# Two chains for the two layer norms, the store of y behind the moves of k, and a first turn whose k is turned on TensorE

## The chip, the cores and the metric

The kernel runs on one core of one Trainium2 chip. The metric is the device time of one execution in microseconds (us); less is better. Engines are named as the profile names them: PE is TensorE, DVE is VectorE, ACT is ScalarE, POOL is GpSimd, SP is SyncE, which here only issues DMAs.

## What is computed

One transformer block on x of shape (16, 512, 256), float32. An attention with positive random features, a residual and a layer norm, then a three-layer MLP whose weights are signs, a residual and a second layer norm:

```python
x = layernorm(x + attention(x))       # 16 heads of 16, 64 features a head, causal sums in chunks of 128
h = relu(s0 * (concat[x, -x] @ sign(k0))) * 2
h = relu(s1 * (h @ sign(k1))) * 2
x = layernorm(x + s2 * (h @ sign(k2)))
```

In a chunk of 128 tokens the attention needs, for each pair of heads, the features of k with tokens on the partitions (for the running state, k^T v) as well as with features on the partitions (for the scores). The features come out in the second form; turning them into the first is one of the things that the change touches.

## The kernel before, in words

There are 16 sequences, and each engine runs a program of its own that is written out by hand; semaphores hold them together. One turn of the program, `sequence(f, a, following)`, does the attention of sequence a and the MLP of sequence f = a - 1, woven into each other, and turns the input of the sequence that follows. The first turn, `sequence(None, 0, 1)`, has no MLP; 14 turns follow in a hardware loop, one more stands behind it, and `end` does the last MLP alone, in two halves.

In a turn of the loop PE projects q, k, v (L1150), turns the normed attention output of f (L1160), does the MLP's first layer (L1176) and second layer (L1192, `hidden1`), with the four groups of attention features (L1221, `project_group`) in between, then four chunks of scores (L1239), causal sums (L1259, L1264) and state updates (L1276, `add_state`), the output projection (L1286) and the MLP's third layer (L1204, `mlp_out`). PSUM has a ring of four banks for the attention and a ring of two, `fring`, for the MLP: `hidden1(m)` may write bank m % 2 when DVE has read `hidden1(m - 2)` out of it (L771, function `hidden` on DVE, which follows ACT's reading in L518).

Per feature group DVE reads two of four blocks out of PSUM (L985), clips them (L990) and clips the results of ACT's exponentials (L994). The features of k are in groups 0 and 1.

The features of k are turned in two steps: DMAs move blocks of 32 (`move_k`, L334, four DMAs a call), 32 of them issued by SP (`move`, first the 16 of chunk 0) and 16 by ACT, and DVE transposes inside the blocks (L844, `turn_k`) into `kf`. The first turn does this as well. ACT also copies the running state (L624) and, in the first turn, makes the MLP's weights out of the signs (L554, three or four pieces in each chunk).

Both layer norms need a scale per token, made on DVE by `layernorm_scales` (L908 to L935, a chain of 14 small instructions, nearly each waiting for the one before). At the end of a loop turn one such chain makes the scales of both norms at once, eight columns wide: that of the attention output of a, which ACT applies at the start of the next turn (L542, `layernorm_out`), and that of y, the output of f. POOL applies the latter in the next turn in four instructions (`finish`, L492 and L495), after it has made the unit vectors and kept the residual (L481). Then SP stores y, ahead of loading the next x and of the moves of k: `store(i, ...)`, `load(i + 3, ...)`, `move(i + 2)`, `load_blocks(i + 4)`. The y buffer is free for the next turn's `residual2` (L897) when the store has landed.

Of the kernel before, what the change touches and what calls it, by code (L numbers as in the profile page):

```python
# [26 lines left out]
ACT = mybir.ActivationFunctionType  # L27
AX_X = mybir.AxisListType.X

P = 128  # L30
# [91 lines left out]

V_FIRST, V_LOOP, V_LAST = 34, 38, 38
P_STEPS = 2 * 3 * 4
# [19 lines left out]
def build(nc, x, wqkv, bqkv, wout, bout, omega, nodes, weights, k0, k1, k2, s0, s1, s2, out):  # L144
# [7 lines left out]
    with ctx:  # L152
# [124 lines left out]
        xln_ready = sem("xln_ready")  # L277
        ln_scaled = sem("ln_scaled")
        y_centred = sem("y_centred")
        y_ready = sem("y_ready")  # L280
# [14 lines left out]
        def f_full(eng, n, seq):  # L295
            eng.wait_ge(f_filled[n % F_RING], seq * F_TURNS + (n // F_RING + 1))

# [44 lines left out]
        def _(sp):  # L342
# [57 lines left out]
            load(1, 1)  # L400
            move(0)
            load_blocks(2)
# [5 lines left out]
            with sp.Fori(0, B - 4) as i:  # L408
                store(i, i * 2 + 2)
                load(i + 3, (i + 2) + 1)  # L410
                move(i + 2)
                sp.wait_ge(x_turned, (i + 1) * KT + KT)
                load_blocks(i + 4)
            store(B - 4, (B - 4) * 2 + 2)
            load(B - 1, B - 1)
            move(B - 2)
            store(B - 3, (B - 3) * 2 + 2)
            move(B - 1)
            store(B - 2, (B - 2) * 2 + 2)
# [9 lines left out]
        def _(pool):  # L429
# [55 lines left out]
            def finish(f, scales):  # L485

                pool.wait_ge(ln_scaled, scales)
                for some in range(2):
                    part = slice(some * TT // 2, (some + 1) * TT // 2)
                    mean, scale = (each.unsqueeze(2).to_broadcast([P, TT // 2, EMBED])  # L490
                                   for each in (mv[:, 0, 0, part], rs[:, 1, 0, part]))
                    nc.gpsimd.tensor_tensor(y[:, part, :], y[:, part, :], mean, ALU.subtract  # L492
                                            ).then_inc(y_centred, 1)
                    pool.wait_ge(y_centred, f * 2 + some + 1)
                    nc.gpsimd.tensor_tensor(y[:, part, :], y[:, part, :], scale, ALU.mult).then_inc(y_ready, 1)  # L495
# [8 lines left out]
            with pool.Fori(0, B - 2) as i:  # L504
                unit_vectors(i + 2, i * P_STEPS + 3 * P_STEPS // 2)
                keep(i + 2)
                finish(i, i + 2)
            finish(B - 2, B + 2)


        @block.scalar
        def _(act):
# [32 lines left out]
            def mlp_weights(some):  # L545
# [3 lines left out]
                for layer, k in some:  # L549
# [9 lines left out]
                    ins.then_inc(w_ready, 1)  # L559

            def sequence(f, a, following):
                if f is not None:
                    act.wait_ge(ln_scaled, f + 1)
                    layernorm_out(f)
                if a is not None:
# [41 lines left out]
                if f is not None:  # L607
                    hidden(5, f)
                else:
                    copy_in(following)  # L610

                act.wait_ge(feat_ready, a * 8 + 4)
                act.wait_ge(feat_exp, a * 2 * PAIRS + 8)
                move_k(act, 1, 2)
                for c in range(TT):
                    if f is not None and c in (0, 2):
                        hidden(6 + c // 2, f)
                    if c == 0:
                        move_k(act, 1, 3)
                    if a is not None and c < TT - 1:  # L620
                        act.wait_ge(s_filled, a * (TT - 1) + c + 1)
                        for hl in range(2):
                            part = slice(FD * hl, FD * (hl + 1))
                            act.activation(  # L624
                                state[part, :, hl, :], s_ps[part, 0:PAIRS * 2 * HD].rearrange(
                                    "p (g c) -> p g c", g=PAIRS), ACT.Copy).then_inc(s_copied, 1)
                    if c == 0:
                        move_k(act, 2, 2)
                        move_k(act, 2, 3)
                    if f is None:  # L630
                        mlp_weights((tuple((1, k) for k in range(3)),
                                     tuple((1, k) for k in range(3, 6)),
                                     ((1, 6), (1, 7), (2, 0)),
                                     ((2, 1), (0, 0), (0, 1)))[c])

            def end(f):

                def rows(part):
                    act.wait_ge(ln_scaled, f + 1 + part)
                    for t in range(2 * part, 2 * part + 2):  # L640

                        n = F_L2 + t
                        act.wait_ge(f_drained[n % F_RING], 1 + (f - 1) * F_TURNS + n // F_RING + 1)
                        layernorm_out(f, (t,))

# [17 lines left out]
                def last_row(part):  # L663
                    t = 2 * part + 1
                    act.wait_ge(ln_scaled, f + 4 + part)
                    act.activation(y[:, t, :], y[:, t, :], ACT.Identity, bias=rs[:, 2, 0, t:t + 1],
                                   scale=rs[:, 1, 0, t:t + 1]).then_inc(last_by_act, 1)

                rows(0)
                turned(0)  # L670
                first(0, range(HT // 2))
                rows(1)
                first(0, range(HT // 2, HT))
# [17 lines left out]
        def _(dve):  # L691
# [149 lines left out]
            def turn_k(c, a):  # L841
                dve.wait_ge(k_moved[c], a * 256 + 256)
                for half in range(2):
                    nc.vector.transpose(  # L844
                        kf[:, c, 4 * half:4 * half + 4, :].rearrange("p g f -> p (g f)"),
                        k_blocks[:, c, 4 * half:4 * half + 4, :, :].rearrange("p g f i -> p (g f i)")
                        ).then_inc(kf_made, 1)
# [45 lines left out]
            def residual2(t, f, steps):  # L893

                n = F_L2 + t
                f_full(dve, n, f)
                stt(y[:, t, :], fring[n % F_RING][:, 0:EMBED], col(FINAL), xln[:, t, :], ALU.mult, ALU.add  # L897
                    ).then_inc(f_drained[n % F_RING], 1)
                dve.wait_ge(f_drained[n % F_RING], 1 + f * F_TURNS + n // F_RING + 1)
                steps.mark(nc.vector.bn_stats(stats[:, 0, t, :], y[:, t, :]))  # L900
# [36 lines left out]
            def sequence(f, a, following, base, total):  # L937
# [40 lines left out]
                if f is not None:  # L978
                    hidden(1, f)
                for g, (half, w) in enumerate(GROUPS):  # L980
                    if a is not None:
# [18 lines left out]
                if a is not None:  # L1000
                    for half in range(2):
                        mask(0, half, a)
                    turn_k(0, a)
                if f is not None:

                    hidden(5, f)
                for c in range(TT):
                    if a is not None:
                        if c < TT - 1:
# [5 lines left out]
                            if f is None:  # L1015
                                divide(c, a, steps)
                                mask(c + 1, 1, a)
                                if c < TT - 2:
                                    turn_k(c + 1, a)
                            else:  # L1020
# [18 lines left out]
                if f is not None:  # L1039
# [3 lines left out]
                    residual2(1, f, steps)  # L1043
                residual(TT - 1, a, steps)
                if f is not None:
                    residual2(2, f, steps)
                    residual2(3, f, steps)
                if more:
                    layernorm_scales(slice(int(f is None), 2), steps).then_inc(ln_scaled, 1)
                steps.close()  # L1050

            def end(f, base):
# [30 lines left out]
                def last_row(part):  # L1083
                    t = 2 * part
                    some = slice(2 * part, 2 * part + 2)
                    layernorm_scales(slice(0, 1), steps, some).then_inc(ln_scaled, 1)
                    dve.wait_ge(ln_scaled, f + 4 + part)
                    ts(y[:, t, :], y[:, t, :], mv[:, 0, 0, t:t + 1], rs[:, 1, 0, t:t + 1],
# [7 lines left out]

                layernorm_scales(slice(0, 1), steps).then_inc(ln_scaled, 1)
                second(0, range(HT))
# [12 lines left out]
            nc.vector.memset(col(SPARE + 1), 0.0).then_inc(f_drained[1], 1)  # L1111
            nc.vector.memset(col(SPARE + 2), 0.0).then_inc(stored, 16)
            feature_constants()
            dve.wait_ge(bqkv_loaded, 16)
# [9 lines left out]
        def _(pe):  # L1124
# [5 lines left out]
            def f_bank_free(n, seq):  # L1130
                pe.wait_ge(f_drained[n % F_RING], 1 + seq * F_TURNS + n // F_RING)

# [3 lines left out]
            def f_taken(n, seq):  # L1136
                pe.wait_ge(f_drained[n % F_RING], 1 + seq * F_TURNS + n // F_RING + 1)

# [87 lines left out]
            def scores(c, half, a):  # L1226

                for j in range(4):
# [5 lines left out]
                    for odd in range(2):  # L1234
# [6 lines left out]
                        if j == 3:  # L1241
                            ins.then_inc(ring_filled[n % RING], 1)

            def causal_sum(c, half, a):

# [22 lines left out]

            def add_state(c, a):
                pe.wait_ge(kf_made, a * (TT - 1) * 2 + 2 * (c + 1))  # L1270
                if c:
# [23 lines left out]
            def sequence(f, a, following):  # L1295
# [30 lines left out]

                for c in range(TT):
                    if f is not None:

# [4 lines left out]
                    if a is not None:  # L1334
# [3 lines left out]
                        elif f is None:  # L1338
# [3 lines left out]
                            causal_sum(c, 1, a)  # L1342
                            add_state(c, a)
                            scores(c + 1, 1, a)
# [115 lines left out]
```

## Time and profile before

| what | value |
|---|---|
| median of 3 runs | 1338.93 us (1338.68 to 1341.0) |
| the profiled execution's own time | 1338.06 us |
| its span, first to last instruction | 1336.3 us |
| PE busy | 1293.7 us, 97% of the span |
| DVE, ACT, POOL busy | 1057.0, 540.8, 279.9 us (79%, 40%, 21%) |
| granted TensorE clock, mean | 0.989 of full |
| chain that ended last | PE 87%, DVE 4%, DMA 2%, ACT 2%, SP's queue 2% |
| first turn, until PE turns the first normed output | 0 to 88.2 us |
| one turn of the loop | 79.8 to 80.6 us |
| last turn and end | from 1209.6 us |

The table is read from the top: the span is nearly all of the time, and PE is busy nearly all of it, so an instruction elsewhere matters only where PE stands still for it. The chain that ended last follows the end of the program back from wait to wait; the shares that are not PE's are the places where PE waited.

### The profile page before, as it was taken

Reading aid. Unit: us, or ns where it says so; the run is one execution under the profiler, and the core shown is the slowest. Engines: PE = TensorE matmul, PEld = TensorE weight load, DVE = VectorE, ACT = ScalarE, POOL = GpSimd, SP = SyncE. Lnnn points to the kernel's source line nnn. Section 1 sums busy time; section 2 is a strip of 40 time slices with the busy share of each in tenths; the row PEclk is TensorE's granted clock in tenths of the full one; section 3 lists DMA queues with packets and bytes.
Section 4 is the critical chain, followed back from the end, with each engine's and each line's share of the span. In section 5 each row is a group of like instructions: output and inputs, shape, how many; then the busy total and the mean of one; then the engine's idle time right before and its main releaser. Section 6 shows DMA issues by size and latency. Waiting matters only on the chain.

```text
span 1336.3 us, 35855 instructions
## 1 busy us (share of the span) xinstructions
PE 1293.7 (97%) x13872; PEld 845.7 (63%) x13872; DVE 1057.0 (79%) x2388; ACT 540.8 (40%) x937; POOL 279.9 (21%) x526
## 2 busy tenths in 40 slices
PE   5799999999999999999999999999999999999987
PEld 3565757567575665757567575665757567575677
DVE  5887878878787887878878787887878778787884
ACT  2665152352614435152352615435162352615431
POOL 3021050401405022050401305022050401405010
PEclk8799999999999999999999999999999999999999
DMA  4402214041230403214041231403213040220300
GB/s 126 72 10 47 36 37 60 2 80 18 50 48 31 66 2 64 35 37 60 2 80 18 52 46 33 65 2 65 33 39 58 2 82 16 51 31 16 49 2 32
DMA packets 291533, 55.38 MB, mean 41 GB/s; under 512 B 272696, under 2 KB 291000, under 8 KB 291384
## 3 DMA queue, kind: packets, MB, share of 16 engines
q1 hardware_dynamic: 221752, 44.61, 17.1%
q10 hardware_dynamic: 69632, 8.40, 4.4%
q8 instruction: 139, 2.28, 0.7%
q14 instruction: 10, 0.08, 0.0%
HBM read 19.40 MB, written 8.39 MB: 21 GB/s over the span
## 4 chain that ended last, share of the span: by engine, by line
PE 87%; DVE 4%; DMA 2%; ACT 2%; SPq 2%; issue 1%; ACTq 0%; DVEq 0%
PE fring L1192 27%; PE ring L1150 12%; PE ring L1239 8%; PE fring L1204 7%; PE ring L1221 5%; PE ring L1286 5%; PE o_ps L1259 4%; PE fring L1176 4%; PE s_ps L1276 4%; PE o_ps L1264 3%; DMA k_blocks<-feat 2%; PE ring L1401 2%; PE o_ps L1176 2%; PE s_ps L1176 2%; SPq L334 2%
## 5 line engine op out<-in xcount | busy, mean ns | idle before, releaser
L1192 PE MATMUL fring<-h,w 128*128 128x512 f16 x1920 | 434.9, 379 | 0.0
L1192 PEld LDWEIGHTS fring<-h,w 128*128 128x128 f16 x1920 | 180.4, 98 | 215.0
L461 POOL TENSOR_TENSOR rn_t<-rn 128x64 f32<-128x64 f32 x93 | 27.2, 292 | 921.2 <-DVE ssq L808 916.3
L854 DVE TENSOR_TENSOR xn<-ring,causal 128x512 f32<-128x512 f32 x256 | 159.1, 682 | 58.5 <-PE ring L1239 58.5
L518 ACT ACTIVATE h<-fring 128x512 f16<-128x512 f32 x180 | 106.8, 593 | 201.5 <-PE fring L1192 185.3
L1150 PE MATMUL ring<-wqkv_sb,xT 128*128 128x512 f32 (+1 forms) x512 | 175.4, 493 | 3.8 <-DMA wqkv_sb<-in_Wqkv 1.9
L771 DVE SCALAR_TENSOR_TENSOR h<-fring,h 128x512 f16<-128x512 f32 x180 | 120.6, 683 | 41.2 <-ACT h L518 39.5
L985 DVE TENSOR_SCALAR feat<-ring,cst 128x512 f32<-128x512 f32 x128 | 97.8, 805 | 66.9 <-PE ring L1221 66.9
L1150 PEld LDWEIGHTS ring<-wqkv_sb,xT 128*128 128x128 f32 x512 | 94.8, 192 | 75.2 <-issue 66.8
L542 ACT ACTIVATE xln<-xres,rs 128x256 f32<-128x256 f32 x64 | 33.3, 589 | 251.7 <-DVE rs L935 251.7
L1239 PE MATMUL ring<-feat 64*128 64x128 f32 x2048 | 133.6, 280 | 0.9 <-DVE feat L994 0.9
L1239 PEld LDWEIGHTS ring<-feat 64*128 64x128 f32 x2048 | 120.6, 189 | 10.6 <-issue 7.0
L591 ACT ACTIVATE feat<-ring,cst 128x512 f32<-128x512 f32 x128 | 92.5, 773 | 55.2 <-PE ring L1221 55.2
L1204 PE MATMUL fring<-w,h 128*128 128x256 f16 x960 | 112.3, 273 | 0.7 <-DVE y L897 0.7
L1204 PEld LDWEIGHTS fring<-w,h 128*128 128x128 f16 x960 | 93.9, 98 | 17.3 <-DVE y L897 1.0
L624 ACT ACTIVATE state<-s_ps 64x256 f32<-64x256 f32 x96 | 36.2, 378 | 166.4 <-PE s_ps L1276 150.1
L1259 PE MATMUL o_ps<-xn,v 128*32 128x128 f32 x2048 | 96.3, 277 | 3.8 <-ACT state L624 3.6
L1221 PE MATMUL ring<-xnb,om 32*128 32x128 f32 x2048 | 80.8, 293 | 13.1 <-DVE xnb L833 10.3
L1221 PEld LDWEIGHTS ring<-xnb,om 32*128 32x128 f32 x2048 | 67.8, 194 | 40.3 <-issue 36.1
L604 ACT ACTIVATE feat<-feat,cst 128x512 f32<-128x512 f32 x128 | 85.1, 718 | 0.0
L596 ACT ACTIVATE feat<-feat,cst 128x512 f32<-128x512 f32 x128 | 85.0, 716 | 0.0
L1264 PE MATMUL o_ps<-feat,state 128*32 128x128 f32 x1536 | 77.7, 274 | 0.0
(143 smaller groups left out, 1726.7 us busy)
## 6 DMA issues: line engine op xcount, KB each, us to landing
k_blocks<-feat SPq DMA_DIRECT2D x512, 32.0 KB, 2.0
x_land<-in_x SPq DMA_DIRECT2D x16, 512.0 KB, 4.2
k_blocks<-feat ACTq DMA_DIRECT2D x256, 32.0 KB, 2.0
out<-y SPq DMA_DIRECT2D x15, 512.0 KB, 3.2
x_blocks<-in_x SPq DMA_DIRECT2D x112, 64.0 KB, 2.2
h<-in_k SPq DMA_DIRECT2D x1, 1024.0 KB, 7.4
wqkv_sb<-in_Wqkv SPq DMA_DIRECT2D x1, 768.0 KB, 4.3
h<-in_k SPq DMA_DIRECT2D x1, 512.0 KB, 7.0
```

Source lines behind the costliest of these rows:

```text
L518: act.activation(dst, bank, ACT.Relu).then_inc(f_high, 1)
L771: stt(dst, bank, 0.0 if relu else X_SCALE, hi, ALU.max if relu else ALU.mult, ALU.subtract).then_inc(taken, 1)
L854: tt(probs[:, 2 * half + odd, :, :], ring[n % RING][:, :].rearrange("p (h t) -> p h t", h=4), causal[:, :].unsqueeze(1).to_broadcast([P, 4 ...
L985: ts(features(g, j), projected(g, j), col(NEG_SQRT2S), col(NODE), ALU.mult, ALU.add).then_inc(ring_drained[n % RING], 1)
L1150: ins = mm(ring[n % RING][:, 0:hi - lo], xT[:, k, t * P:(t + 1) * P], wqkv_sb[:, k, lo:hi], start=(k == 0), stop=(k == KT - 1))
L1176: ins = mm(l0_bank(m), w0[:, k, m * P:(m + 1) * P], xlnT[:, k, part, :], start=(k + part == 0), stop=(k == KT - 1 and part == 1))
L1192: ins = mm(fring[n % F_RING][:, :], w1[:, k, m * P:(m + 1) * P], h0[:, k, part, :], start=(k + part == 0), stop=(k == HT - 1 and part == 1))
L1204: ins = mm(fring[n % F_RING][:, 0:EMBED], h1[:, k, part, t * P:(t + 1) * P], w2[:, k, :], start=(k + part == 0), stop=(k == HT - 1 and par ...
L1221: ins = mm(ring[n % RING][:, j * P:(j + 1) * P], om[rows, 4 * half + j, :], xnb[rows, :, at:at + 2 * HD], start=True, stop=True)
L1239: ins = mm(ring[n % RING][:, j * P:(j + 1) * P], feat[part, 1, c, p, :], feat[part, 0, c, p, :], start=True, stop=True)
L1259: ins = mm(o_ps[32 * j:32 * j + 32, 2 * odd + half, :], v[:, c, 4 * half + j, heads], probs[:, 2 * half + odd, j, :], start=True, stop=(c ...
L1264: ins = mm(o_ps[32 * j:32 * j + 32, 2 * odd + half, :], state[:, p, odd, :], feat[:, 0, c, p, :], start=False, stop=True)
```

## The change

Four things change together.

- The two norms' scales are made by two chains, each four columns wide. The attention norm's chain stands behind the last attention residual, ahead of the last two `residual2`. The chain of y stands in the next turn, behind `hidden(1)` and in front of the first feature group. It has a semaphore of its own, `y_scaled`, which POOL's `finish` now waits for.
- Since ACT may now write `xln` while `residual2` still reads it, ACT waits for each tile's `residual2` (`rows`).
- SP stores y behind the moves of k. The moves of sequence 0 are gone from SP and ACT.
- In the first turn k is turned on PE into the two idle `fring` banks (`turn_k`, 8 transposes a chunk), and ACT copies both banks into `kf`.

```diff
             with sp.Fori(0, B - 4) as i:
-                store(i, i * 2 + 2)
                 load(i + 3, (i + 2) + 1)
                 move(i + 2)
+                store(i, i * 2 + 2)
                 sp.wait_ge(x_turned, (i + 1) * KT + KT)
                 load_blocks(i + 4)
...
             def finish(f, scales):
-                pool.wait_ge(ln_scaled, scales)
+                pool.wait_ge(y_scaled, scales)
...
+            def rows(f, tiles, scaled):
+                act.wait_ge(ln_scaled, scaled)
+                for t in tiles:
+                    n = F_L2 + t
+                    if f is not None:
+                        act.wait_ge(f_drained[n % F_RING], F_BEFORE + 1 + (f - 1) * F_TURNS + n // F_RING + 1)
+                    layernorm_out(f, (t,))
...
+                    if f is None and c < TT - 1:
+                        for half in range(2):
+                            act.wait_ge(f_filled[half], c + 1)
+                            act.activation(kf[:, c, 4 * half:4 * half + 4, :].rearrange("p g f -> p (g f)"),
+                                           fring[half][:, :], ACT.Copy).then_inc(f_drained[half], 1)
...
                 if f is not None:
                     hidden(1, f)
+                    layernorm_scales(slice(0, 1), steps).then_inc(y_scaled, 1)
...
                 residual(TT - 1, a, steps)
+                if more:
+                    layernorm_scales(slice(1, 2), steps).then_inc(ln_scaled, 1)
                 if f is not None:
                     residual2(2, f, steps)
                     residual2(3, f, steps)
-                if more:
-                    layernorm_scales(slice(int(f is None), 2), steps).then_inc(ln_scaled, 1)
...
+            def turn_k(c):
+                for half in range(2):
+                    pe.wait_ge(f_drained[half], 1 + c)
+                    for j in range(4):
+                        ins = turn(fring[half][:, j * P:(j + 1) * P], feat[:, 1, c, 4 * half + j, :], ident[:, :])
+                    ins.then_inc(f_filled[half], 1)
```

The first place is ACT in the first turn, from the copies of the next input on (kf is the turned k, w the MLP's weights, state the running state). Before:

```order
L538 ACTIVATE xT<-s_ps 128x512
L334 DMA k_blocks<-feat 32x8x32 x8
L624 ACTIVATE state<-s_ps 64x8x32 x2
L334 DMA k_blocks<-feat 32x8x32 x8
L554 ACTIVATE w<-h,cst 128x1024 x3
L624 ACTIVATE state<-s_ps 64x8x32 x2
L554 ACTIVATE w<-h,cst 128x1024 x3
```

Now:

```order
L540 ACTIVATE xT<-s_ps 128x512
L630 ACTIVATE kf<-fring 128x512 x2
L640 ACTIVATE state<-s_ps 64x8x32 x2
L556 ACTIVATE w<-h,cst 128x1024 x3
L630 ACTIVATE kf<-fring 128x512 x2
L640 ACTIVATE state<-s_ps 64x8x32 x2
L556 ACTIVATE w<-h,cst 128x1024 x3
```

The 16 DMA issues are gone, and each chunk has two copies more.

The second place is DVE in a turn of the loop, from the last `hidden` ahead of the feature groups (h is the MLP's hidden layer; mv, rs and stats belong to the norms). Before:

```order
L771 SCALAR_TENSOR_TENSOR h<-fring,h 128x512
L293 REGISTER_ALU
L985 TENSOR_SCALAR feat<-ring,cst 128x4x4x32 x2
L990 TENSOR_SCALAR feat<-feat 128x4x4x32 x2
```

Now (of the chain's 14 instructions the first and the last stand here):

```order
L779 SCALAR_TENSOR_TENSOR h<-fring,h 128x512
L917 TENSOR_TENSOR mv<-stats 128x4
```

```order
L944 SCALAR_TENSOR_TENSOR rs<-mv,rs 128x4
L296 REGISTER_ALU
L996 TENSOR_SCALAR feat<-ring,cst 128x4x4x32 x2
L1001 TENSOR_SCALAR feat<-feat 128x4x4x32 x2
```

A whole chain has come between `hidden(1)` and the first feature group, in each turn of the loop and in the last one.

## Rows read from the trace of the kernel before

**Rows 1.** Windows, one loop turn: us, then busy us of PE, PEld, DVE, ACT, POOL.

```profile
88.20:168.40 80.20, 80.06 (x857) 51.06 (x856) 65.33 (x143) 32.38 (x56) 13.80 (x29) 1.00 0.21 35
```

**Rows 2.** List of waits: total us, times, longest.

```profile
PE s_ps L1276 <- DVE kf L844: 5.1, 7, 2.9
```

**Rows 3.** Timeline of the first turn (start us, us, engine line op xcount [idle before]).

```profile
55.06 1.12 PE L1276 MATMUL s_ps<-v,kf 128*64 128x32 f32 x32 [2.88 <-DVE kf L844]
...
63.20 3.50 ACT L554 ACTIVATE w<-h,cst 128x1024 f16<-128x1024 uint8 x3 [6.19 <-issue]
...
66.73 0.78 ACT L624 ACTIVATE state<-s_ps 64x256 f32<-64x256 f32 x2
...
72.22 1.12 PE L1276 MATMUL s_ps<-v,kf 128*64 128x32 f32 x32
...
75.42 0.43 PE L1259 MATMUL o_ps<-xn,v 128*32 128x128 f32 x8
```

**Rows 4.** Timeline, the nearest instructions to the new transposes and copies.

```profile
48.55 0.61 ACT L538 ACTIVATE xT<-o_ps 128x512 f32<-128x512 f32 x1
...
408.74 1.04 PE L1160 MATMUL fring<-ident,xln 128*128 128x128 f32 x8
```

**Rows 5.** Timeline of one loop turn, 425 to 437 us, on DVE, POOL and PE.

```profile
425.61 1.05 POOL L492 TENSOR_TENSOR y<-y,mv 128x512 f32<-128x512 f32 x1
426.83 0.69 DVE L771 SCALAR_TENSOR_TENSOR h<-fring,h 128x512 f16<-128x512 f32 x1 [0.96 <-ACT h L518]
...
429.10 1.53 DVE L985 TENSOR_SCALAR feat<-ring,cst 128x512 f32<-128x512 f32 x2 [1.58 <-PE ring L1221]
430.55 0.75 DVE L990 TENSOR_SCALAR feat<-feat 128x512 f32<-128x512 f32 x2
432.20 0.69 DVE L771 SCALAR_TENSOR_TENSOR h<-fring,h 128x512 f16<-128x512 f32 x1
433.60 3.63 PE L1192 MATMUL fring<-h,w 128*128 128x512 f16 x16
433.77 1.53 DVE L985 TENSOR_SCALAR feat<-ring,cst 128x512 f32<-128x512 f32 x2 [0.88 <-PE ring L1221]
435.88 0.93 DVE L994 TENSOR_SCALAR feat<-feat 128x512 f32<-128x512 f32 x2
```

**Rows 6.** Timeline, the chain of scales four columns wide, its first and last instruction.

```profile
81.97 0.17 DVE L908 TENSOR_TENSOR mv<-stats 128x4 f32<-128x4 f32 x1
...
84.52 0.16 DVE L935 SCALAR_TENSOR_TENSOR rs<-mv,rs 128x4 f32<-128x4 f32 x1
```

**Rows 7.** Timeline of DVE beside POOL, and L816 alone (min/median/max ns).

```profile
22.79 2.12 POOL L470 TENSOR_TENSOR xn<-qk,rn 128x512 f32<-128x512 f32 x2
22.96 0.93 DVE L696 TENSOR_SCALAR rn<-ssq 128x64 int32<-128x64 int32 x1
23.81 0.18 DVE L808 TENSOR_SCALAR ssq<-ssq 128x64 f32<-128x64 f32 x1
...
L816 DVE TENSOR_TENSOR rn_t<-rn x3: 225/225/965, 24.0 to 26.3; 128x64 f32<-128x64 f32 x3
```

**Rows 8.** SP's moves, DMA issues to landing, kf on DVE, a late landing, its DMA queues.

```profile
436.33 10.64 SPq L334 DMA_DIRECT2D k_blocks<-feat  x16
...
436.33 23.23 SPq L334 DMA_DIRECT2D k_blocks<-feat  x32
...
k_blocks<-feat SPq DMA_DIRECT2D x512, 32.0 KB, 2.0
...
450.07 1.29 DVE L844 STREAM_TRANSPOSE kf<-k_blocks 128x512 f32<-128x512 f32 x2
...
366.06 4.06 DMA k_blocks<-feat
...
q8 instruction: 1, 0.02, 4.5%
```

**Rows 9.** Timeline, the next instruction that writes y.

```profile
472.62 0.47 DVE L897 SCALAR_TENSOR_TENSOR y<-fring,cst,xln 128x256 f32<-128x256 f32 x1
```

More of the change, by code:

```diff
@@ L121 @@
 F_TURNS = F_USES // F_RING
-V_FIRST, V_LOOP, V_LAST = 34, 38, 38
+F_BEFORE = 3
+V_FIRST, V_LOOP, V_LAST = 34, 54, 54
 P_STEPS = 2 * 3 * 4
@@ L278, in build @@
         ln_scaled = sem("ln_scaled")
+        y_scaled = sem("y_scaled")
         y_centred = sem("y_centred")
@@ L295, in f_full @@
         def f_full(eng, n, seq):
-            eng.wait_ge(f_filled[n % F_RING], seq * F_TURNS + (n // F_RING + 1))
+            eng.wait_ge(f_filled[n % F_RING], seq * F_TURNS + (n // F_RING + 1 + F_BEFORE))
         spare = [o_ps[:, :, :].rearrange("p a t -> p (a t)"), s_ps[:, :]]
@@ L400, in _ @@
             load(1, 1)
-            move(0)
             load_blocks(2)
@@ L408, in _ @@
             with sp.Fori(0, B - 4) as i:
-                store(i, i * 2 + 2)
                 load(i + 3, (i + 2) + 1)
                 move(i + 2)
+                store(i, i * 2 + 2)
                 sp.wait_ge(x_turned, (i + 1) * KT + KT)
                 load_blocks(i + 4)
-            store(B - 4, (B - 4) * 2 + 2)
             load(B - 1, B - 1)
             move(B - 2)
+            store(B - 4, (B - 4) * 2 + 2)
+            move(B - 1)
             store(B - 3, (B - 3) * 2 + 2)
-            move(B - 1)
             store(B - 2, (B - 2) * 2 + 2)
@@ L507, in _ @@
                 finish(i, i + 2)
-            finish(B - 2, B + 2)
+            finish(B - 2, B)
         @block.scalar
@@ L559, in mlp_weights @@
                     ins.then_inc(w_ready, 1)
+            def rows(f, tiles, scaled):
[5 more added lines that the diff above has]
+                    layernorm_out(f, (t,))
             def sequence(f, a, following):
                 if f is not None:
-                    act.wait_ge(ln_scaled, f + 1)
-                    layernorm_out(f)
+                    rows(f, range(TT), f + 1)
                 if a is not None:
@@ L610, in sequence @@
                     copy_in(following)
-                act.wait_ge(feat_ready, a * 8 + 4)
-                act.wait_ge(feat_exp, a * 2 * PAIRS + 8)
-                move_k(act, 1, 2)
+                if f is not None:
+                    act.wait_ge(feat_ready, a * 8 + 4)
+                    act.wait_ge(feat_exp, a * 2 * PAIRS + 8)
+                    move_k(act, 1, 2)
                 for c in range(TT):
+                    if f is None and c < TT - 1:
[3 more added lines that the diff above has]
+                                           fring[half][:, :], ACT.Copy).then_inc(f_drained[half], 1)
                     if f is not None and c in (0, 2):
                         hidden(6 + c // 2, f)
-                    if c == 0:
+                    if c == 0 and f is not None:
                         move_k(act, 1, 3)
@@ L626, in sequence @@
                                     "p (g c) -> p g c", g=PAIRS), ACT.Copy).then_inc(s_copied, 1)
-                    if c == 0:
+                    if c == 0 and f is not None:
                         move_k(act, 2, 2)
@@ L636, in end @@
             def end(f):
[L638 to L644, printed above, removed]
                 def turned(part):
@@ L664, in last_row @@
                     t = 2 * part + 1
-                    act.wait_ge(ln_scaled, f + 4 + part)
+                    act.wait_ge(ln_scaled, f + 3 + part)
                     act.activation(y[:, t, :], y[:, t, :], ACT.Identity, bias=rs[:, 2, 0, t:t + 1],
                                    scale=rs[:, 1, 0, t:t + 1]).then_inc(last_by_act, 1)
-                rows(0)
+                rows(f, range(TT // 2), f + 1)
                 turned(0)
                 first(0, range(HT // 2))
-                rows(1)
+                rows(f, range(TT // 2, TT), f + 2)
                 first(0, range(HT // 2, HT))
@@ L841, in turn_k @@
             def turn_k(c, a):
-                dve.wait_ge(k_moved[c], a * 256 + 256)
+                dve.wait_ge(k_moved[c], a * 256)
                 for half in range(2):
@@ L898, in residual2 @@
                     ).then_inc(f_drained[n % F_RING], 1)
-                dve.wait_ge(f_drained[n % F_RING], 1 + f * F_TURNS + n // F_RING + 1)
+                dve.wait_ge(f_drained[n % F_RING], 1 + F_BEFORE + f * F_TURNS + n // F_RING + 1)
                 steps.mark(nc.vector.bn_stats(stats[:, 0, t, :], y[:, t, :]))
@@ L1002, in sequence @@
                         mask(0, half, a)
-                    turn_k(0, a)
+                    if f is not None:
+                        turn_k(0, a)
                 if f is not None:
@@ L1017, in sequence @@
                                 mask(c + 1, 1, a)
-                                if c < TT - 2:
-                                    turn_k(c + 1, a)
                             else:
@@ L1086, in last_row @@
                     layernorm_scales(slice(0, 1), steps, some).then_inc(ln_scaled, 1)
-                    dve.wait_ge(ln_scaled, f + 4 + part)
+                    dve.wait_ge(ln_scaled, f + 3 + part)
                     ts(y[:, t, :], y[:, t, :], mv[:, 0, 0, t:t + 1], rs[:, 1, 0, t:t + 1],
@@ L1095, in end @@
                 first(1, range(HT))
-                layernorm_scales(slice(0, 1), steps).then_inc(ln_scaled, 1)
+                layernorm_scales(slice(0, 1), steps).then_inc(y_scaled, 1)
                 second(0, range(HT))
@@ L1112, in _ @@
             nc.vector.memset(col(SPARE + 2), 0.0).then_inc(stored, 16)
+            nc.vector.memset(stats[:, 0, :, :], 0.0)
             feature_constants()
@@ L1130, in f_bank_free @@
             def f_bank_free(n, seq):
-                pe.wait_ge(f_drained[n % F_RING], 1 + seq * F_TURNS + n // F_RING)
+                pe.wait_ge(f_drained[n % F_RING], 1 + F_BEFORE + seq * F_TURNS + n // F_RING)
             def taken(n, seq):
@@ L1136, in f_taken @@
             def f_taken(n, seq):
-                pe.wait_ge(f_drained[n % F_RING], 1 + seq * F_TURNS + n // F_RING + 1)
+                pe.wait_ge(f_drained[n % F_RING], 1 + F_BEFORE + seq * F_TURNS + n // F_RING + 1)
             def turn_in(a):
@@ L1267, in causal_sum, with add_state @@
                     ins.then_inc(o_filled, 1)
-            def add_state(c, a):
-                pe.wait_ge(kf_made, a * (TT - 1) * 2 + 2 * (c + 1))
+            def add_state(c, a, first=False):
+                if first:
+                    for half in range(2):
+                        pe.wait_ge(f_drained[half], 1 + c + 1)
+                else:
+                    pe.wait_ge(kf_made, (a - 1) * ((TT - 1) * 2) + 2 * (c + 1))
                 if c:
@@ L1327, in sequence @@
                 for c in range(TT):
+                    if f is None and c < TT - 1:
+                        turn_k(c)
                     if f is not None:
@@ L1342, in sequence @@
                             causal_sum(c, 1, a)
-                            add_state(c, a)
+                            add_state(c, a, True)
                             scores(c + 1, 1, a)
```

## The prediction

> **What bounds the kernel now.** I read three views, in this order. First the windows, for one turn of the loop: PE is busy 80.06 of 80.20 us [rows 1], at the full granted clock (column after POOL). So the loop, which is most of the time, is bound by PE, and an edit on DVE, ACT, POOL or SP can only cost there, or give back the little that PE waits. Second the list of waits, for that little: PE waits for `kf`, the turned features of k, 5.1 us in seven waits, the longest 2.9 us [rows 2]. The longest is the first turn's [rows 3], so the loop holds some 2.2 us of this kind. Third the timeline of the first turn, where PE is not the bound: it stands 2.88 us ahead of the first state update (55.06), and later ACT stands 6.19 us on "issue" ahead of its weights (63.20), because the instruction stream in front of them is DMA issues [rows 3]. ACT's next copy of the state (66.73) stands behind those weights, and PE goes on behind the copy. That stretch is where the change can gain.
>
> The sums below are made against the profiled execution (1338.06 us by itself, 0.87 below the median of 1338.93) and then put on the median. About 0.2%, 2.7 us, is what a measurement of this kernel can tell from no change.
>
> **The first turn.** Removed: 32 moves on SP, 16 on ACT and six DVE transposes. Added: 8 transposes on PE and two copies on ACT for each of three chunks. Neither has a row here; the nearest rows are eight fp32 transposes of the same shape, 1.04 us, and ACT's copy of 128x512 out of PSUM, 0.61 us [rows 4]. So a chunk adds 1.04 us to PE and 1.2 us to ACT.
>
> - PE's stall began at 55.06 - 2.88 = 52.18 [rows 3]. The transposes add 1.04 us, the copies run beside the sums and scores that PE does between them and the state update, so the first update starts at 53.2 instead of 55.06, 1.8 us earlier.
> - From there ACT is the chain. Update 1.12 to 54.3, state 0.78 to 55.1, three weight pieces 3.5 to 58.6 [rows 3], the copies of chunk 1 1.2 to 59.8, update to 60.9, state to 61.7, weights to 65.2, copies of chunk 2 to 66.4. The third update starts at 66.4 where it started at 72.22, and the last chunk's sums follow 3.2 us behind it as before (75.42 - 72.22): 69.6.
> - That is **-5.8 us**. Bounds: only the first 1.8 us if something else holds the later chunks; -7.0 if one pair of copies finds ACT idle.
>
> DVE loses 6 x some 0.65 us of transposes and gets nothing new here. Behind the last chunk the turn is the same work.
>
> **The chain of y in front of the features, 14 turns and the last.** The attention chain is moved and loses half its columns: no gain, as PE reaches what it feeds only at 408.74 [rows 4], with the chain and ACT's work long done. ACT's added waits for `residual2` have the same cover. The chain of y is added to DVE behind `hidden(1)`: its four-wide form ran from 81.97 to 84.68, 2.7 us [rows 6]. `hidden` ends at 427.52 and the first `L985` started at 429.10, after 1.58 us of idle time for PE [rows 5]. So it now starts at about 430.2, **1.05 us later**; 1.6 of the 2.7 us lie in idle time.
>
> Behind that chain also starts POOL's `finish`, four instructions of 1.05 us, which had begun at 425.61 and were nearly over at 429.9, just ahead of the first `L990` [rows 5]. Now they run from 430.25 to about 434.5, beside `L990` and `L994`, which read and write SBUF as POOL does. What that costs has no row in the loop; the nearest is the first turn: beside POOL's pair of 22.79 to 24.91, `L696` took 0.93 us and one of three equal `L816` 0.965 instead of 0.225, each ending as a POOL instruction ended, and `L808`, directly behind `L696`, took 0.18 [rows 7]. I read it so: a DVE instruction of that kind that comes while POOL's is under way stands till the end of it, and what follows it without a gap passes. Then the first `L990`, asked for at 431.6, stands till POOL's second instruction ends at 432.4, +0.8, and the rest of `L990`, `L994` and `L771` goes through in one go. `L771` ends at 432.89 + 1.05 + 0.8 = 434.7. PE needs it (its bank) for the second half of the 16 matmuls of 433.60: 433.60 + 8 x 0.227 = 435.4 [rows 5]. **0.7 us are left and PE doesn't stand.** The next `L985` starts at 434.7 instead of 433.77, 0.9 late; a group later the idle 0.9 us in front of it have taken this back.
>
> The Trainium skill ("SBUF — State Buffer", section "SBUF: two separate sides") says that DVE and GpSimd share a port pair under an exclusive lock, which whichever comes first keeps for its whole instruction; the 0.93 and 0.965 us agree. It speaks against this change: by that rule POOL's third instruction, where it starts ahead of DVE's second, keeps DVE standing once more, which is the first rival, and the sum would be that rival's.
>
> What is late next are SP's moves: they start with the clipped features of the second group at 436.33 [rows 8], now 0.9 later. Chunk 0's sixteen take 10.64 us to issue and 2.0 to land, about 448.4, and DVE takes them at 450.07 [rows 8]: a margin of 1.7, of which 0.8 is left. But in 9 of the 14 turns the last one landed late, after some 4 us as at 366.06, with a packet of instruction fetch on its DMA engine [rows 8], and there DVE took it on the spot. If the fetch sets that landing, moves that are issued 0.9 later land no later; and PE's 24 transposes ahead of the loop shift where its fetches fall. I take **0**, between -2.2 (no landing late) and +8 (9 x 0.9).
>
> **The rest.** Storing y behind all moves: SP is through at 436.33 + 23.23 = 459.6 [rows 8], 0.9 later now, and the buffer is written next at 472.62 [rows 9]; 12 us for the store to land: 0. The load of x no longer stands behind the store's wait: 0, as PE doesn't wait for it.
>
> **Sum.** 1338.06 - 5.8 = 1332.3 for the profiled execution, **1333.1 us** on the median. With the first turn's bounds and small changes of the landings its own range is 1329.5 to 1336.2.
>
> **The rivals.**
>
> 1. *POOL comes in between DVE's instructions.* For it: nothing in the rows shows DVE holding its turn over a whole row of large instructions, and one of three `L816` was caught [rows 7]. Against it: `L808` passed. With POOL's third instruction behind the first `L990` and its fourth behind the second, each hand-over costs DVE 1.05 us more: `L771` ends at 434.7 + 2.1 = 436.8, and PE stands 436.8 - 435.4 = 1.4 us in each of 15 turns, +21: **1354**, slower. The point from which it decides is `L771` ending past 435.4, 0.7 us later than forecast; one hand-over alone gives 0.35 x 15 = +5: 1338, no change.
> 2. *The late landings become later.* For it: the nine turns have no margin. Against it: they come with the fetch. With 0.9 us in all nine, +8: **1341.2** and a little more where clean landings lose their 0.8; with half of them 1337, no change.
> 3. *The first turn doesn't shorten as the diff says.* DVE has its own masks, sums and weights there, and PE could wait for it in ACT's place; then only the first 1.8 us come: **1337.1**, no change. Against it: ACT's state (66.73) stands behind its weights and its issues, and DVE only loses work.
>
> **How the numbers follow.** The forecast 0.57: its gain hangs on rows of the same stretch, and its risk on one reading of two durations. Rival 1 has 0.26: 0.15 with both hand-overs (slower), 0.11 with one (no change). Rival 2 has 0.12: 0.08 for all nine (1341 to 1343, slower), 0.04 for half. Rival 3 has 0.05. So faster 0.57, within 0.2% 0.20, slower 0.23. The range runs from 1329.5 to 1344: it takes in all but the two hand-overs (0.15) and the ends of the forecast's own spread.
>
> **What would show it.** Right: the third state update of the first turn near 66.4, the last sums near 69.6, and ACT without a wait on "issue"; the first `L985` of a loop turn about 1 us later against PE; the first group's pair of clips, `L990`, longer than 0.75 us by up to 0.8, beside POOL's second instruction, with `L771` behind it done before PE's ninth matmul; loop turns of 79.8 to 80.6 us as before. Wrong: PE waiting for DVE's `h` or for a bank of `fring` in each turn (rival 1), waits for `kf` of more than 2.2 us in the loop (rival 2), a first turn that is shorter by 2 us or less (rival 3). The forecast also falls if PE's granted clock drops in the loop behind a new wait.

## The result and the profile after

The changed kernel takes 1350.01 us (median of 4 runs, 1348.69 to 1351.83), the kernel before 1339.4 beside it: ratio 1.0082, 95% interval 1.0069 to 1.0094. It is slower, outside the range that was given. The span grew from 1336.3 to 1348.1 us, but not everywhere: PE turns the first normed output at 83.1 us where it was 88.2, so the first turn gives 5.1 us and the rest of the program takes 16.9 back.

The timeline of the first turn in the changed kernel, PE and ACT, columns as in [rows 3]:

```profile
53.24 1.13 PE L1299 MATMUL s_ps<-v,kf 128*64 128x32 f32 x32
...
54.41 0.78 ACT L640 ACTIVATE state<-s_ps 64x256 f32<-64x256 f32 x2 [2.66 <-PE s_ps L1299]
55.21 3.51 ACT L556 ACTIVATE w<-h,cst 128x1024 f16<-128x1024 uint8 x3
58.75 1.08 ACT L630 ACTIVATE kf<-fring 128x512 f32<-128x512 f32 x2
...
67.13 1.13 PE L1299 MATMUL s_ps<-v,kf 128*64 128x32 f32 x32
...
70.33 0.43 PE L1278 MATMUL o_ps<-xn,v 128*32 128x128 f32 x8
83.08 1.04 PE L1171 MATMUL fring<-ident,xln 128*128 128x128 f32 x8
```

The first state update starts at 53.24 (forecast 53.2), the third at 67.13 (66.4), the last sums at 70.33 (69.6, before 75.42). ACT has no "issue" left ahead of its weights.

The list of waits of the changed kernel, PE's part (columns as in [rows 2]):

```profile
PE s_ps L1299 <- DVE kf L853: 8.4, 14, 1.0
PE fring L1203 <- DVE h L779: 7.2, 14, 0.5
```

Both stand behind the first turn: in the loop, and in the one turn behind it. PE waits for `h` once in each of 14 turns, which it never did, and for `kf` 8.4 us where it had 2.2 [rows 2]. With 2.5 us more of PE's time in the matmuls that the wait for `h` cuts in two (434.9 before, 437.4 now) and 0.4 on its own instruction issue this makes 7.2 + 6.2 + 2.5 + 0.4 = 16.3 of the 16.9 us; the rest is not assigned.

The timeline of one loop turn in the changed kernel, the stretch that answers to [rows 5]:

```profile
424.79 0.69 DVE L779 SCALAR_TENSOR_TENSOR h<-fring,h 128x512 f16<-128x512 f32 x1 [0.95 <-ACT h L520]
425.40 0.15 DVE L917 TENSOR_TENSOR mv<-stats 128x4 f32<-128x4 f32 x1
...
427.94 0.16 DVE L944 SCALAR_TENSOR_TENSOR rs<-mv,rs 128x4 f32<-128x4 f32 x1
428.04 1.53 DVE L996 TENSOR_SCALAR feat<-ring,cst 128x512 f32<-128x512 f32 x2
...
428.18 1.04 POOL L494 TENSOR_TENSOR y<-y,mv 128x512 f32<-128x512 f32 x1 [4.55 <-DVE rs L944]
429.30 1.04 POOL L497 TENSOR_TENSOR y<-y,rs 128x512 f32<-128x512 f32 x1
429.49 2.31 DVE L1001 TENSOR_SCALAR feat<-feat 128x512 f32<-128x512 f32 x2
...
430.29 1.22 POOL L494 TENSOR_TENSOR y<-y,mv 128x512 f32<-128x512 f32 x1
431.59 1.10 POOL L497 TENSOR_TENSOR y<-y,rs 128x512 f32<-128x512 f32 x1
431.72 1.59 DVE L1005 TENSOR_SCALAR feat<-feat 128x512 f32<-128x512 f32 x2
433.23 0.68 DVE L779 SCALAR_TENSOR_TENSOR h<-fring,h 128x512 f16<-128x512 f32 x1
...
433.97 1.90 PE L1203 MATMUL fring<-h,w 128*128 128x512 f16 x8 [0.51 <-DVE h L779]
```

`L996` starts 2.56 us behind the end of `hidden` at 425.48; before it was 1.58: the chain (17 instructions, not the 14 told above) costs 0.98, as forecast. But the pair `L1001` takes 2.31 instead of 0.75 us and the pair `L1005` 1.59 instead of 0.75, the time of a pair that waits for nothing. One by one: the first clip ends at 430.62, 0.28 behind POOL's second instruction, the second at 431.80, 0.28 behind POOL's third, the third at 432.98, 0.28 behind POOL's fourth; the fourth takes 0.41. Here DVE and POOL **take turns, instruction by instruction**. `L779` ends at 433.91, 8.43 us behind the `hidden` of 425.48, where it was 5.37 [rows 5], so 3.06 later; PE allowed 2.5 (435.4 - 432.89).

The moves of k in the changed kernel, SP's queue, and the DMA queues in the same 2.2 us (packets, MB, share):

```profile
436.38 11.40 SPq L337 DMA_DIRECT2D k_blocks<-feat  x16
...
442.38 2.73 SPq L337 DMA_DIRECT2D k_blocks<-feat  x3
...
q8 instruction: 1, 0.02, 2.7%
```

The 16 take 11.40 us where they took 10.64 [rows 8], because three of them take 2.73 us while PE's instruction fetch runs on q8. Counted from the turn's start (where PE begins to turn the normed output), such a packet stood at 39.0 to 39.7 us before, behind the 16 issues and on the last landing; it stands at 35.4 to 36.8 now, among them. That q8 carries PE's instructions is seen in before_pad below, where added PE instructions move its packets.

### The profile page after: what moved, and what is told of

The parts are those of the page before. It is cut to its first block, busy times and chain, and to the rows that moved or that the text cites. A ratio compares the mean times of both kernels' runs of the same rounds, so it can differ in the third digit from the quotient of the medians.

```text
span 1348.1 us, 36294 instructions
## 1 busy us (share of the span) xinstructions
PE 1297.6 (96%) x13896; PEld 845.4 (63%) x13896; DVE 1112.6 (83%) x2638; ACT 549.5 (41%) x943; POOL 283.9 (21%) x526
## 4 chain that ended last, share of the span: by engine, by line
PE 74%; DVE 12%; SPq 4%; ACT 4%; issue 3%; DMA 2%; ACTq 1%; DVEq 0%
PE fring L1203 18%; PE ring L1161 12%; PE fring L1215 7%; PE ring L1250 7%; PE ring L1309 5%; PE fring L1187 4%; PE s_ps L1299 4%; SPq L337 4%; PE o_ps L1278 4%; PE o_ps L1283 3%; PE ring L1232 2%; PE ring L1426 2%; DMA k_blocks<-feat 2%; DVE feat L996 2%; PE o_ps L1187 2%
## 5 line engine op out<-in xcount | busy, mean ns | idle before, releaser
L1203 PE MATMUL fring<-h,w 128*128 128x512 f16 x1920 | 437.4, 380 | 7.2 <-DVE h L779 7.2
L779 DVE SCALAR_TENSOR_TENSOR h<-fring,h 128x512 f16<-128x512 f32 x180 | 120.0, 680 | 39.7 <-ACT h L520 39.6
L996 DVE TENSOR_SCALAR feat<-ring,cst 128x512 f32<-128x512 f32 x128 | 97.4, 801 | 17.5 <-PE ring L1232 17.5
L1232 PE MATMUL ring<-xnb,om 32*128 32x128 f32 x2048 | 80.8, 293 | 13.1 <-DVE xnb L841 10.3
```

What stands on the lines that cost most here:

```text
L779: stt(dst, bank, 0.0 if relu else X_SCALE, hi, ALU.max if relu else ALU.mult, ALU.subtract).then_inc(taken, 1)
L996: ts(features(g, j), projected(g, j), col(NEG_SQRT2S), col(NODE), ALU.mult, ALU.add).then_inc(ring_drained[n % RING], 1)
L1203: ins = mm(fring[n % F_RING][:, :], w1[:, k, m * P:(m + 1) * P], h0[:, k, part, :], start=(k + part == 0), stop=(k == HT - 1 and part == 1))
L1232: ins = mm(ring[n % RING][:, j * P:(j + 1) * P], om[rows, 4 * half + j, :], xnb[rows, :, at:at + 2 * HD], start=True, stop=True)
```

## The experiments

Each ratio is to the kernel before on the same chip.

**first_turn_alone.** The chains, ACT's waits and SP's order are undone; what is left of the change:

```diff
-            move(0)
+    if f is None and c < TT - 1:   # PE
+        turn_k(c)
+    ...                            # ACT: both banks copied into kf
```

> The first turn of the change alone; the chains, ACT's waits and the store of y as before. Three theories of why the whole change costs 10.6 us: PORT (POOL's finish and DVE's clips take turns at the first feature group, which stalls PE there and makes SP's moves late), CHAIN (the 2.7 us of the chain of y in front of the features are enough by themselves), FETCH (the added PE instructions ahead of the loop move PE's instruction fetches onto the moves of k). The trace of the change shows the first turn 5.1 us shorter. PORT and CHAIN: only that, 1339.4 - 5.1 = 1334.3 us, no wait of PE for h, waits for kf in the loop about 2.2 us as before. FETCH: fetches some 3 us earlier in each turn and the waits for kf change with them: 1340 if they cost here what they cost in the change (some 6 us of waits for kf), about 1332 if the landings that were late before now come on time.

1330.24 us, ratio 0.9944 [0.9931, 0.9958]. In this trace the first turn is 4.6 us shorter, and the loop 2.6: PE no longer waits for `kf` there at all. That is 2 us more than PORT and CHAIN said, the better of FETCH's two ends.

**old_first_turn.** The first turn undone, the rest of the change kept.

> The change without its first turn: the two chains, ACT's waits and the store behind the moves. PORT and CHAIN: the loop costs what it costs in the change, 1350.0 + 5.1 = 1355 us, with 0.5 us of waiting for h and some 0.6 us for kf in each of 14 turns. FETCH: the waits for kf (8.4 us in the change) go back to about 2, so 1349; the wait for h stays.

1355.91 us, ratio 1.0134 [1.0114, 1.0154]. The waits of PE:

```profile
PE s_ps L1291 <- DVE kf L848: 15.6, 15, 2.8
...
PE fring L1199 <- DVE h L774: 7.3, 14, 0.5
```

The wait for `h` stays, so it belongs to the loop's part of the change. The waits for `kf` do not fall; they rise to 12.8 behind the first turn: the fetch is back at 39.4 to 40.7 us, on the last landing, and the moves are late as well. The total is that of PORT and CHAIN; FETCH's sign was wrong here.

**finish_late.**

```diff
-def finish(f, scales):
+def finish(f, scales, clips):
     pool.wait_ge(y_scaled, scales)
+    pool.wait_ge(feat_ready, clips)
...
```

> The whole change, but POOL's finish waits until DVE has clipped all four feature groups of the turn (one more wait on a semaphore that is there). PORT: the clips of the first group take 0.75 and 0.93 us again, PE does not wait for h, SP's moves start over 1 us earlier and the waits for kf fall below 3 us: 1350.0 - 9.5 - 6 = 1334.5 us. CHAIN: PE goes on waiting for h, over 1345 us. FETCH: the wait for h goes, those for kf stay near 8 us: 1340.

1332.07 us, ratio 0.9958 [0.9944, 0.9971]: by the ratios 16.6 us from one wait on POOL. The timeline of its loop turn, DVE and then POOL:

```profile
425.24 1.53 DVE L997 TENSOR_SCALAR feat<-ring,cst 128x512 f32<-128x512 f32 x2
426.68 0.75 DVE L1002 TENSOR_SCALAR feat<-feat 128x512 f32<-128x512 f32 x2
427.35 0.76 DVE L1006 TENSOR_SCALAR feat<-feat 128x512 f32<-128x512 f32 x2
...
441.49 1.04 POOL L495 TENSOR_TENSOR y<-y,mv 128x512 f32<-128x512 f32 x1 [20.68 <-DVE feat L1006]
```

The clips are back at 0.75, PE waits in the loop neither for `h` nor for `kf`, and the chain still stands in front of the features: CHAIN falls. So does FETCH, which had the waits for `kf` stay: the fetch still stands at 35.2 to 35.9 us, among the moves, and the sixteen take 10.8 to 12.1 us, but they start on time, and DVE takes chunk 0 at 41.34 us as in the kernel before.

**before_pad.** The kernel before, with PE instructions that do nothing:

```diff
+for _ in range(24):
+    turn(fring[0][:, 0:P], ident[:, :], ident[:, :])
 pe.wait_ge(om_loaded, 16 * OM_LOADS)
```

> The kernel before with 24 more PE transposes of the identity into an idle bank, ahead of the first features, where PE waits 10 us: nothing else. PORT and CHAIN: 1339.4 us, the same. FETCH: PE's fetches in the loop stand some 3 us earlier in each turn and the waits for kf in the loop change from 2.2 us: to about 0 (1337) if the late landings were the fetch's doing, to 6 or more (1344) if an earlier fetch holds up the moves.

1335.68 us, ratio 0.9986 [0.9977, 0.9995]. The fetch stands at 34.6 to 36.0 us instead of 39.0 to 39.7, and all waits for `kf` in the loop are gone; the list has only the first turn's:

```profile
PE s_ps L1276 <- DVE kf L844: 2.8, 1, 2.8
```

So the late landings of the kernel before were the fetch's doing, and some 2 us of the gain of first_turn_alone are most likely the same effect: its fetches stand at the same place (34.6 to 35.8 us), and its loop gains 2.6 us where this one gains 2.4.

**finish_halves.** POOL's four instructions become eight of half the size:

```diff
-for some in range(2):
-    part = slice(some * TT // 2, (some + 1) * TT // 2)
+for some in range(4):
+    part = slice(some, some + 1)
...
```

> The whole change, but POOL's finish is eight instructions of 256 elements a partition where it was four of 512: the same work at the same place. Theory TURNS (DVE and POOL take turns instruction by instruction, so that each clip waits at most for one POOL instruction): POOL's come to some 0.55 us, the clips of the first group wait 4 x some 0.5 instead of 2.2 us in sum after the first wait, hidden ends some 1 us earlier, PE does not wait for h; 1350 - 9.5 - 3 to 6 = 1335 to 1338 us. Theory TOTAL (DVE stands for as long as POOL has work left): L1001 and L1005 take as long as in the change, 1350.

1337.72 us, ratio 1.0006 [0.9997, 1.0015], 10 us less than the change by the ratios. The loop turn, POOL and DVE:

```profile
428.09 0.79 POOL L494 TENSOR_TENSOR y<-y,mv 128x256 f32<-128x256 f32 x1
...
426.80 1.60 DVE L1003 TENSOR_SCALAR feat<-feat 128x512 f32<-128x512 f32 x2
428.33 1.58 DVE L1007 TENSOR_SCALAR feat<-feat 128x512 f32<-128x512 f32 x2
429.83 0.68 DVE L781 SCALAR_TENSOR_TENSOR h<-fring,h 128x512 f16<-128x512 f32 x1
```

All four clips are caught now, but each takes 0.83 to 0.85 us in place of 1.26, so it stands for half as long; `h` ends in time, and the wait for it is gone. TURNS holds, TOTAL falls. 6.2 us of waits for `kf` stay: the moves start 1.4 us late, and the fetch is among them.

**after_pad.** The changed kernel with 45 such transposes.

> The whole change with 45 more PE transposes into an idle bank ahead of the first features, where PE waits 10 us: PE's instruction fetches move in the loop, from 24, 36 and 46 us behind the turn's start to about 29, 41 and 50, so that hardly one meets the first 16 moves of k (29.7 to 40 us). If the waits for kf are half the fetch's doing: the 16 issue in 10 us instead of 10.6 to 11.3, land by 41.7 and PE waits for kf under 3 us instead of 8.4: 1350 - 6 = 1344; the wait for h (0.5 a turn) stays. If they come from the late clips alone: 1350. If a fetch meets the last landing instead: 1355.

1358.75 us, ratio 1.0162 [1.0148, 1.0176]. The waits of PE:

```profile
PE ring L1161 <- issue: 12.8, 13, 1.3
PE fring L1203 <- DVE h L779: 7.2, 14, 0.5
...
PE s_ps L1299 <- DVE kf L853: 4.5, 11, 0.6
```

The shift was mis-sized (fetches came to 20, 32 and 43.7 us, not 29, 41 and 50), so a packet still meets the moves; the waits for `kf` fell to about half. What costs is new: in 13 turns PE stands 0.8 to 1.3 us for its own next instruction, at the fifth matmul of the loop's body. A fetch packet ends 0.2 to 0.6 us before PE stops there, and the next, at 79.5 to 79.9 us, starts only 1.3 to 1.7 us after PE has gone on; what exactly PE waits for is not shown.

**first_turn_store.** As first_turn_alone, with the store behind the moves.

```diff
-store(i, i * 2 + 2)
 load(i + 3, (i + 2) + 1)
 move(i + 2)
+store(i, i * 2 + 2)
...
```

> The first turn of the change and the store of y behind the moves; one chain of scales as before. The store has 12 us to land and the load of x goes ahead of it: 1330.2 us, as the first turn alone. If the later store holds up the loads behind it or the next y: some us slower, with waits of PE for xT or of DVE for y.

1332.03 us, ratio 0.9964 [0.9951, 0.9978]. In four turns PE waits for `L1306`, 1.3 us in all, because the last moves of chunk 2 land late. The timeline of another turn in which they do, though not late enough for PE to wait, ACT's queue and DVE:

```profile
369.21 6.03 ACTq L336 DMA_DIRECT2D k_blocks<-feat  x7
...
377.69 1.30 DVE L853 STREAM_TRANSPOSE kf<-k_blocks 128x512 f32<-128x512 f32 x2 [0.65 <-DMA k_blocks<-feat]
```

In first_turn_alone the same seven took 4.99 us and DVE did not wait. The store now runs beside ACT's last moves. The long issue is not the store's alone, as two turns of first_turn_alone have a last issue of 1.9 us too. What sets the two apart is the landing: with the store behind the moves ACT's last one lands 54.8 to 55.4 us behind the turn's start in six turns, without it at 54.3 at the latest.

**meet_alone.** first_turn_store, and POOL's finish starts at the turn's first clip; no chain in front of the features.

```diff
 pool.wait_ge(ln_scaled, scales)
+pool.wait_ge(feat_clipped, clips)
```

> No chain of y in front of the features: the first turn of the change, the store behind the moves, one chain as before; but POOL's finish waits for the first clip of the turn, so that its four instructions meet the other clips of the first group. PORT: the second clip and both L1003 wait for a POOL instruction each, some 1 us each, 3 us in sum; hidden ends 0.3 to 0.6 us too late for PE in each of 14 turns, SP's moves 2 us late with waits for kf: 1330 + 14 x (0.5 to 1.2) = 1337 to 1347 us. CHAIN: without the chain in front of the features nothing is lost, 1330.2.

1332.35 us, ratio 0.9973 [0.9961, 0.9984]. PORT's figure is wrong. The clips do meet POOL:

```profile
424.54 0.75 DVE L1001 TENSOR_SCALAR feat<-feat 128x512 f32<-128x512 f32 x2
425.21 2.44 DVE L1005 TENSOR_SCALAR feat<-feat 128x512 f32<-128x512 f32 x2
427.58 0.68 DVE L781 SCALAR_TENSOR_TENSOR h<-fring,h 128x512 f16<-128x512 f32 x1
```

but only two of them, which stand 0.84 us each, since the second had begun (at 424.88) before POOL did (425.04). `hidden` ends 1.37 us later than before, under the 2.5 that PE allows, SP's moves start 0.4 to 0.5 later, and nothing is lost. So the meeting by itself, at this size, costs nothing either; three clips caught without a chain were not tried. The store stands behind the moves here too, and PE has none of the waits of first_turn_store for `L1306`.

**two_chains_late.** finish_late with the chain run twice in front of the features.

```diff
+steps.mark(layernorm_scales(slice(0, 1), steps))
 layernorm_scales(slice(0, 1), steps).then_inc(y_scaled, 1)
```

> The kernel of finish_late (POOL's finish behind the clips, so that nothing meets them), but the chain of y stands twice in front of the features: 2.9 us more on DVE, no POOL near. Theory BUDGET (any delay of the first group is free up to some 2.5 us for hidden and 1.7 us for the moves of k, whatever makes it): the first group is 3.9 us late, hidden ends 1.4 us after PE needs it, 14 x 1.5 = 21 us, and the moves that are late by 2.5 us against PE add waits for kf: 1353 to 1375 us. Theory PORT (only the meeting of clips and POOL costs): 1332.

1360.53 us, ratio 1.0174 [1.0155, 1.0193]: a delay without any POOL near costs as much, so the size of the delay decides and not its maker. Where PE waits was forecast wrongly:

```profile
PE ring L1234 <- DVE feat L998: 14.2, 30, 0.7
```

It stands for the next group's bank, which `L998` reads 3.7 us later than before, and behind that it doesn't wait for `h`, and for `kf` only once, 0.3 us. The waits are half of the 27 us by which the span is longer than that of finish_late: PE's busy time in the matmuls `L1234`, which the wait cuts into pieces, grows from 80.8 to 95.1 us.

**after_store_first.** The changed kernel with y stored ahead of the moves again (the diff of first_turn_store backwards).

> The whole change, but y is stored ahead of the moves of k again; POOL's finish ends at 26 us into the turn and the moves start at 29.7, so the store has time. If the place of the store counts for nothing: 1350. If it costs here what first_turn_store against first_turn_alone showed: 1348.2.

1346.93 us, ratio 1.0068 [1.0051, 1.0086], against 1.0082 for the change. In this pair as in first_turn_store against first_turn_alone the later store costs some 2 us; the intervals overlap in both, and meet_alone lacks the wait, so the sign is likely and the size is not settled.

## Why the prediction was wrong

Four kernels with the new first turn and the store behind the moves stand side by side:

| | POOL's finish away from the clips | finish among the clips |
|---|---|---|
| no chain in front of the features | 0.9964 (first_turn_store) | 0.9973 (meet_alone, two clips caught) |
| chain in front | 0.9958 (finish_late) | 1.0082 (the change, three caught) |

At the sizes tried neither part costs by itself; together they pass the time that PE leaves DVE. That it is the time which decides, and not the meeting, two_chains_late shows: a chain that is twice as long costs without any meeting.

- **The first turn** held: -5.8 us forecast, -5.1 measured, with the chain of updates, states, weights and copies on ACT as told. The third update came 0.7 late: PE got to each update later than the copies alone would have it (ACT's state waited 1.3 and 1.8 us for PE's update).
- **The chain** held: 1.05 us forecast, 0.98 measured, and finish_late shows that it is free.
- **The step that failed** is "the rest of `L990`, `L994` and `L771` goes through in one go". Only the first clip was to stand; three did, 2.40 us instead of 0.8 over the two pairs. `hidden` ended 0.5 us after PE needed it instead of 0.7 before. It is the first rival, which had 0.26; its price of 1.4 us a turn for two hand-overs was too high, since it added whole POOL instructions (1.05) where a caught clip stood 0.84, and since 0.3 of the 2.40 us of standing took the place of gaps that these rows of DVE had before. Measured were 0.5 us of wait and some 0.2 for the matmuls that it cuts in two, 9.7 us in 14 turns. That the rival's 1354 came near the 1350 measured is in part luck: it had 21 us here and nothing for the moves of k.
- **The moves of k**, costed at 0 between -2.2 and +8, cost 6.2. They started 2.1 us later in the turn and not 0.9, a consequence of the same step, which took the margin of 1.7; and the fetch, which the added transposes moved off the last landing as guessed, fell on the tenth to twelfth of the 16 moves. It takes both. In first_turn_alone and finish_late the fetch is harmless, because the moves are on time. The late moves alone are harmless too: in the last turn of old_first_turn they start just as late (29.69 us) but meet no fetch, land at 41.6, before DVE takes chunk 0 at 42.02, and PE doesn't wait for it. And of the change's 14 turns with late moves the one whose sixteen issued fastest (10.92 us) is the one in which PE doesn't wait for chunk 0. The bound of +8 was also misread: it counted nine landings that DVE took on the spot, while the trace has ten of 3.4 to 4.2 us, of which DVE took six on the spot, the six waits of the loop.
- **The number of turns** was 14 and not 15: the first loop turn has no y to finish.
- **The store** was costed at 0 with 12 us of cover for y. The cover held; what was left out is the other traffic, ACT's last moves, likely some 2 us.

The sum with what was measured: -5.1 + 9.7 + 6.2 + 0.4 = +11.2, against 11.8 in the spans.

With the Trainium skill's rule of an exclusive lock on the shared port pair, held for a whole instruction ("SBUF — State Buffer", section "SBUF: two separate sides"), the trace agrees: each caught clip ended 0.28 us behind a POOL instruction's end. The sentence of the prediction that drew the first rival from it was the one to follow. The Trainium skill also says ("Runtime: NRT & Kernel Launch", section "Instruction fetch mechanics") that the cost of crossing a 16 KiB boundary is mostly hidden. The trace of the kernel before agrees as far as PE itself goes: nine packets of 16 KiB come in a turn of the loop, and PE stands 0.5 us in all for its own next instruction. Not hidden are the landing of a DMA that such a packet meets (2 us over the loop, by before_pad) and the 12.8 us of PE standing in after_pad.

## What to carry to other kernels

Before work is put behind a new semaphore, ask what else that semaphore releases and what it will then run beside: the chain was free, but it held POOL's finish back until it met the clips. Budget the delays of one engine together, against the nearest deadline that they share, and not each alone; which deadline is nearest depends on where the delay falls (`h` in the change, the next group's bank in two_chains_late). And a change ahead of a hardware loop moves the instruction fetches inside it, so an effect of a few us there is tested with instructions that do nothing.

The best ratio is that of the first turn alone, 0.9944 to the kernel before; its interval overlaps those of finish_late and first_turn_store.

## What the runs showed of the hardware

- DVE's fp32 SBUF-to-SBUF clips and POOL's tensor operations alternate one by one; a caught clip takes 1.26 us instead of 0.42, and POOL's own goes from 1.04 to 1.10 and 1.22. With POOL's instructions halved a caught clip takes 0.83 to 0.85.
- Beside a 16 KiB instruction fetch one of the changed kernel's first 16 moves took between 0.95 and 1.8 us to issue in place of 0.61, and in the kernel before the last one took between 3.4 and 4.2 us to land in place of 2.1.
- Where PE's fetches fall in a hardware loop shifted with PE instructions added ahead of it: by some 4 us with 24 transposes (before_pad). With 45 (after_pad) PE stood 0.8 to 1.3 us for its own next instruction in 13 turns.
